# Swin attention in steps of four window tiles: small score products on parts of the array, keys placed by transfers, softmax in place

**Profiler page.** One profiled execution on the slowest core, in us unless ns is written; L12 is line 12 of the kernel. 1 busy time (PEld: TensorE's weight loads), 2 busy tenths in 40 slices (PEclk: granted clock), 3 DMA queues, 4 the chain that ended last, 5 costly groups with the idle time before them and its releaser, 6 DMA issues.

```text
span 935.4 us, 20160 instructions; the slowest of 8 cores (930.4 to 935.4 us)
## 1 busy us (share of the span) xinstructions
PE 871.4 (93%) x7678; PEld 474.5 (51%) x7678; DVE 612.9 (66%) x1104; ACT 602.0 (64%) x1190; POOL 387.0 (41%) x464
## 2 busy tenths in 40 slices
PE   6989999999899999899899899999989988989995
PEld 3446666643466666444753574484467443333332
DVE  4458888964688889638573674666367455766563
ACT  2466766687666666775777667777666764446552
POOL 2078778720878888203430060051015001345453
PEclk9899999999999999999999999999999997999997
DMA  3150000000000000002000000000000000000000
GB/s 76 20 160 2 2 2 2 2 2 1 2 3 2 3 2 2 2 1 56 1 1 1 2 1 1 1 2 1 0 2 1 1 1 1 9 9 10 18 10 17
DMA packets 16980, 10.09 MB, mean 11 GB/s; under 512 B 14965, under 2 KB 15605, under 8 KB 16726
## 3 DMA queue, kind: packets, MB, share of 16 engines
q1 hardware_dynamic: 16494, 8.71, 3.8%
q10 hardware_dynamic: 392, 0.09, 0.0%
HBM read 7.04 MB, written 1.61 MB: 9 GB/s over the span
## 4 chain that ended last, share of the span: by engine, by line
PE 82%; DVE 6%; ACT 6%; issue 2%; POOL 2%; DMA 1%; SPq 0%; POOLq 0%; DVEq 0%; ACTq 0%
PE bank L680 10%; PE bank L230 8%; PE bank L388 8%; PE bank L378 7%; PE bank L1601 5%; PE bank L1582 5%; PE bank L688 5%; PE bank L744 4%; PE bank L1151 3%; PE bank L1162 2%; PE bank L1065 2%; PE bank L727 2%; PE bank L749 2%; PE bank L1140 2%; PE bank L1282 2%
## 5 line engine op out<-in xcount | busy, mean ns | idle before, releaser
L875 POOL TENSOR_TENSOR ssb<-ssb,smax 128x392 f32<-128x392 f32 x128 | 107.8, 843 | 53.8 <-DVE smax L834 53.8
L763 ACT ACTIVATE prob<-ssb 128x392 f32<-128x392 f32 x128 | 69.0, 539 | 92.6 <-POOL ssb L875 90.5
L680 PE MATMUL bank<-kbd,qbd 128*128 128x392 f32 x256 | 118.9, 549 | 3.1 <-issue 3.0
L870 POOL TENSOR_TENSOR kbd<-ksb,headmask 128x392 f32<-128x392 f32 x128 | 108.4, 848 | 0.9 <-ACT ksb L804 0.9
L249 ACT ACTIVATE rs<-bank,rows 128x396 f32<-128x396 f32 (+1 forms) x128 | 74.3, 591 | 53.5 <-PE bank L230 49.8
L230 PE MATMUL bank<-KS,spread 128*128 128x396 f32 (+1 forms) x240 | 100.6, 544 | 8.2 <-ACT KS L243 2.8
L1242 POOL TENSOR_TENSOR qs<-raw,qm 99x512 f32<-99x512 f32 x16 | 17.2, 1077 | 207.3 <-DVE qm L1212 207.3
L1630 ACT ACTIVATE hid<-bank,mv 128x396 f32<-128x396 f32 x128 | 68.6, 588 | 52.2 <-PE bank L1582 52.0
L848 DVE RECIPROCAL rcp<-bank 128x196 f32<-128x196 f32 x64 | 88.3, 1380 | 17.4 <-PE bank L749 16.8
L1678 POOL TENSOR_TENSOR pos<-pos 128x396 f32<-128x396 f32 x56 | 57.6, 1029 | 66.6 <-DVE pos L1664 66.3
L688 PEld LDWEIGHTS bank<-ident,prob 128*128 128x128 f32 x512 | 63.4, 141 | 40.9 <-issue 23.0
(11 more groups left out here) (224 smaller groups left out, 1723.8 us busy)
## 6 DMA issues: line engine op xcount, KB each, us to landing
lw<-in_lin_w SPq DMA_DIRECT2D x4, 512.0 KB, 10.2
pos<-in_positions SPq DMA_DIRECT2D x1, 1584.0 KB, 10.6
out<-raw SPq DMA_DIRECT2D x14, 99.0 KB
tw<-in_tok_w SPq DMA_DIRECT2D x2, 512.0 KB, 4.5
rel<-in_rpb_rev SPq DMA_DIRECT2D x49, 3.1 KB, 2.5
mw<-in_moe_w SPq DMA_DIRECT2D x1, 520.0 KB
w1f<-in_moe_w SPq DMA_DIRECT2D x1, 512.0 KB
KS<-in_patches SPq DMA_DIRECT2D x1, 392.0 KB, 5.5
```

The lines of the kernel that those rows point to most:

```text
L680: pe.matmul(banks[1 + i % 2][:, 0:HEADS * WIN], qbd[:, (i // NW) % 2, i % NW, :], kbd[:, i % 4, :, :], start=True, stop=True).then_inc(sa[ ...
L870: pool.tensor_tensor(kbd[:, g % 4, :, :], k.unsqueeze(1).broadcast_to([P, HEADS, WIN]), headmask[:, :].unsqueeze(2).broadcast_to([P, HEADS ...
L875: pool.tensor_tensor(ssb[:, i % 3, :, :], ssb[:, i % 3, :, :], smax[:, i % 3, :].unsqueeze(2).broadcast_to([P, HEADS, WIN]), ALU.subtract) ...
```

**Timings so far.**

- time, median of 3 runs: 938.79 us (938.26 to 939.06)
- the profiled execution's own time: 937.43 us
- its span on the slowest core (core 6): 935.4 us
- TensorE busy: 871.4 us (93%), 7678 matmul records
- VectorE / ScalarE / GpSimd busy: 612.9 / 602.0 / 387.0 us
- chain that ended last: TensorE 82%, VectorE 6%, ScalarE 6%
- spans of the cores: 930.4 to 935.4 us, granted clock 0.976 to 0.983

**Task.**

```python
def _swin_block(x, p, shift, rpi, amask):
    h = _layernorm(x, p['n1g'], p['n1b']).reshape(B, H, W, C)
    if shift > 0:
        h = jnp.roll(h, (-shift, -shift), axis=(1, 2))
    xw = _window_partition(h)
    qkv = (xw @ p['qkv_w'].T + p['qkv_b']).reshape(B_, N, 3, NH, HD).transpose(2, 0, 3, 1, 4)
    q, k, v = (qkv[0], qkv[1], qkv[2])
    attn = jnp.einsum('bhnd,bhmd->bhnm', q * SCALE, k)
    attn = attn + p['rpb'][rpi].transpose(2, 0, 1)[None]
    # shift > 0: attn + amask of the window
    attn = jax.nn.softmax(attn, axis=-1)
    o = jnp.einsum('bhnm,bhmd->bhnd', attn, v).transpose(0, 2, 1, 3).reshape(B_, N, C)
    o = o @ p['proj_w'].T + p['proj_b']
    # windows put back, rolled back, added to x; then the feed-forward part
```

**Patch.**

- A step takes four tiles. Scores are sixteen products a step, of 32 rows (four heads of an image in a row quarter) by 64 columns (49 queries of a window), 4 heads x 49 keys long, into four banks held as one set; VectorE scales and biases all four banks in one instruction straight into `prob`, takes maxima in one, and GpSimd subtracts and ScalarE exponentiates there in place, in two pieces.
- One weight block holds query and key columns: for image 0 queries come out on partitions 0 to 63 and keys on 64 to 127, for image 1 the other way round. The sixteen head blocks of a strip's keys are placed in a cleared `kbd` by sixteen SBUF-to-SBUF transfers on the SyncE queue; GpSimd's masking product is gone.
- Transposes are 113x113, with a permutation that puts the two windows side by side. Values and ones of both images accumulate into the same quadrant of one output bank, so reciprocal, normalisation and projection run once for both images over 196 columns a step.
- Transposed blocks, output and values have one bank set each (before two, two and one). The first strip's projection is issued within the layer norm ahead of the pass; image 1's query and key eviction moves partly to VectorE.

```diff
-                            pe.matmul(banks[1 + i % 2][:, 0:HEADS * WIN], qbd[:, (i // NW) % 2, i % NW, :],
-                                      kbd[:, i % 4, :, :], start=True, stop=True).then_inc(sa["s"], 1)
...
-                            pool.tensor_tensor(kbd[:, g % 4, :, :], k.unsqueeze(1).broadcast_to([P, HEADS, WIN]),
-                                               headmask[:, :].unsqueeze(2).broadcast_to([P, HEADS, WIN]), ALU.mult)\
-                                .then_inc(sa["kbd"], 1)
...
-TW = {"q": 0, "k": 128, "v": 256, "w1": 384, "p": 384 + FF}
-TW["w2"] = TW["p"] + P
+TW = {"qk": 0, "v": 128, "w1": 256, "o": 256 + FF}
+TW["w2"] = TW["o"] + P
 TW_N = TW["w2"] + FF
-TV = {"g1": 0, "b1": 1, "g2": 3, "b2": 4, "p": 6, "f2": 7, "q": 8, "k": 9, "v": 10, "f1": 11}
+TV = {"g1": 0, "b1": 1, "g2": 3, "b2": 4, "o": 6, "f2": 7, "qk": 8, "v": 10, "f1": 11}
...
-            bias = sbt("bias", [P, 4, HEADS * WIN])
-            qbd = sbt("qbd", [P, 2, NW, P])
-            ksb = sbt("ksb", [P, 2, STRIP])
-            kbd = sbt("kbd", [P, 4, HEADS, WIN])
-            probT = sbt("probT", [P, 2, 4, P])
-            osb = sbt("osb", [P, 2, 2, STRIP])
-            ssb = sbt("ssb", [P, 3, HEADS, WIN])
-            smax = sbt("smax", [P, 3, HEADS])
-            prob = sbt("prob", [P, 3, HEADS, C])
-            vb = sbt("vb", [P, 8, 2, HEADS // 2, QUAD])
-            rcp = sbt("rcp", [P, 2, 4 * WIN])
+            bias = sbt("bias", [P, 4, 2, 2, QH * WIN])
+            qk = sbt("qk", [P, 2, 2, STRIP + HALF])
+            kbd = sbt("kbd", [P, 2, QH, STRIP])
+            prob = sbt("prob", [P, 2, 2, 2, 2, QH, C])
+            smax = sbt("smax", [P, 2, 2, 2, 2, QH])
+            probT = sbt("probT", [P, 2, 2, 4, 2, WIN])
+            vb = sbt("vb", [P, 2 * QW, VSTEP])
+            rcp = sbt("rcp", [P, 2, QW * WIN])
+            osb = sbt("osb", [P, 2, STRIP])
...
+            def first_projection(pe, it, norms, k):
+
+                if k == CH - 1:
+                    if it == 0:
+                        pe.wait_ge(s_fs, 2)
+                        pe.wait_ge(s_fb, 2)
+                        pe.wait_ge(s_id, 3 * 16)
+                    project(pe, it, norms, 0)
+
+            def project(pe, it, norms, s):
+
+                pe.wait_ge(s_xn, norms * CH + s + 1)
+                if s == 1:
+                    pe.wait_ge(sa["qa"], it * NW + 1)
+                    pe.wait_ge(sa["qb"], it * NW + 1)
+                elif s:
+                    pe.wait_ge(sa["add"], it * NQD + 2 * s - 2)
+                for h in range(2):
+                    last = pe.matmul(banks[h][:, 0:STRIP], tw[h * C:(h + 1) * C, it, TW["qk"]:TW["qk"] + P],
+                                     XN[h * C:(h + 1) * C, s * STRIP:(s + 1) * STRIP], start=True, stop=True)
+                last.then_inc(sa["qk"], 1)
...
+                    def scores(g):
+                        s, r = divmod(g, 2)
+                        if r == 0:
+                            pe.wait_ge(s_kb[s % 2], at("kbd", NW // 2, s // 2) * KB_DMAS * 16)
+                        if g:
+                            pe.wait_ge(sa["add"], at("add", NQD, g - 1))
+                        pe.wait_ge(sa["qa"], at("qa", NW, min((g + 2) // 2, NW - 1)))
+                        pe.wait_ge(sa["qb"], at("qb", NW, min((g + 2) // 2, NW - 1)))
+                        for pair in range(2):
+                            for w in range(2):
+                                a = (QW * r + 2 * pair + w) * WIN
+                                for h in range(2):
+                                    for f in range(2):
+                                        r0 = h * C + f * QUAD
+                                        last = pe.matmul(
+                                            banks[2 * h + f][w * C:(w + 1) * C, pair * QH * WIN:(pair + 1) * QH * WIN],
+                                            qk[r0:r0 + QUAD, s % 2, h, a:a + C], kbd[r0:r0 + QUAD, s % 2, :, a:a + WIN],
+                                            start=True, stop=True)
+                        last.then_inc(sa["s"], 1)
...
+                    def turned(g, pair):
+                        n = 2 * g + pair
+                        pe.wait_ge(sa["exp"], at("exp", NP, n))
+                        if n:
+                            pe.wait_ge(sa["tev"], at("tev", NP, n - 1))
+                        for h in range(2):
+                            for j in range(HEADS // 2):
+                                f, a = divmod(2 * j, QH)
+                                last = pe.matmul(
+                                    banks[4 + h][0:KEYS, j * KEYS:(j + 1) * KEYS],
+                                    prob[0:KEYS, g % 2, h, f, pair, a:a + 2, :].rearrange("p a m -> p (a m)")[:, 0:KEYS],
+                                    paired[:, :],
+                                    start=True, stop=True, is_transpose=True)
+                        last.then_inc(sa["t"], 1)
...
+                    def projected(s):
+                        pe.wait_ge(sa["nrm"], at("nrm", NQD, 2 * s + 1))
+                        pe.matmul(banks[6][:, 0:STRIP], tw[:, it, TW["o"]:TW["o"] + P], osb[:, s % 2, :],
+                                  start=True, stop=True).then_inc(sa["pj"], 1)
...
+                    def attended(g):
+                        o = banks[6]
+                        pe.wait_ge(sa["vev"], at("vev", NQD, g))
+                        if g:
+                            pe.wait_ge(sa["nrm"], at("nrm", NQD, g - 1))
+                        if g >= 2:
+                            pe.wait_ge(sa["pev"], at("pev", NW, g // 2 - 1))
+                        for pair in range(2):
+                            pe.wait_ge(sa["tev"], at("tev", NP, 2 * g + pair))
                             for h in range(2):
                                 for j in range(HEADS // 2):
+                                    pe.matmul(o[j * QUAD:(j + 1) * QUAD, (QW + 2 * pair) * WIN:(QW + 2 * pair + 2) * WIN],
+                                              ones_of(h), probT[0:KEYS, pair, h, j, :, :].rearrange("p w n -> p (w n)"),
+                                              start=(h == 0), stop=(h == 1))
+                            for w in range(2):
+                                n = 2 * pair + w
+                                for h in range(2):
+                                    for j in range(HEADS // 2):
+                                        last = pe.matmul(o[j * QUAD:(j + 1) * QUAD, n * WIN:(n + 1) * WIN],
+                                                         values_of(QW * g + n, h, j), probT[0:KEYS, pair, h, j, w, :],
+                                                         start=(h == 0), stop=(h == 1))
...
+                    project(pe, it, norms, 1)
+                    for i in ITERS:
+                        if i < NQD:
+                            scores(i)
+                        if 0 <= i - 2 < NQD:
+                            turned(i - 2, 1)
+                        if i >= 4 and i % 2 == 0:
+                            projected(i // 2 - 2)
+                        if 0 <= i - 1 < NQD:
+                            values(i - 1)
+                        if 0 <= i - 2 < NQD:
+                            attended(i - 2)
+                        if i % 2 and (i + 3) // 2 < NW:
+                            project(pe, it, norms, (i + 3) // 2)
+                        if i == NQD + 1:
+                            pe.wait_ge(sa["add"], at("add", NQD, NQD - 1))
+                            variances((0, 1))
+                        if i == NQD + 2:
+                            variances((2, 3))
+                        if 0 <= i - 1 < NQD:
+                            turned(i - 1, 0)
...
+                    def exponential(g, pair):
+                        act.wait_ge(sa["sub"], at("sub", NP, 2 * g + pair))
+                        v = prob[:, g % 2, :, :, pair, :, 0:WIN].rearrange("p h f a m -> p (h f) a m")
+                        act.activation(v, v, ACT.Exp).then_inc(sa["exp"], 1)
+
+                    def turned_stored(g, pair):
+                        act.wait_ge(sa["t"], at("t", NP, 2 * g + pair))
+                        if g:
+                            act.wait_ge(sa["av"], at("av", NP, 2 * g - 2 + pair))
+                        act.activation(probT[0:KEYS, pair, :, :, :, :].rearrange("p h j w n -> p h j (w n)"),
+                                       psum[0:KEYS, 4:6, 0:HEADS // 2 * KEYS]
+                                       .rearrange("p h (j n) -> p h j n", j=HEADS // 2)[:, :, :, 0:2 * WIN], ACT.Copy).then_inc(sa["tev"], 1)
+
+                    def values_stored(g):
+                        act.wait_ge(sa["v"], at("v", NQD, g))
+                        if g >= 2:
+                            act.wait_ge(sa["av"], at("av", NP, 2 * g - 3))
+                        for e in range(2):
+                            o = vb[e * C:(e + 1) * C, QW * (g % 2):QW * (g % 2) + QW, :]\
```

(148 more changed lines are left out.)

314 lines of the change are left out of this document (88 added, 226 removed).

**Forecast.** TensorE was taken to bound the second attention, 141 us a pass. Steps of 6.7 us give 107, 34 less; about 5 and 3 us given back leave 26 a pass, 52 in all: 887 us, 80% range 866 to 915.

**After the run.** Faster: a run takes 4.6% less time than it did.

The new kernel takes 895.39 us (median of four runs, 894.09 to 898.39) against 938.79 us for the kernel before: ratio 0.9543, 95% interval 0.9512 to 0.9574, about 43 us less. It was forecast at 887 us, 866 to 915. The profiled execution has a span of 894.3 us, for 935.4 before.

The account below looks back on a forecast made before the run.

Parts of the forecast that it names:

- TensorE sets the pace, 8.8 us for four tiles: Second attention: TensorE busy 129.45 of 130 us, 2.2 us a tile, 8.8 for four, 141 us a pass.
- Scores of four tiles fall from 3.4 to about 1.0 us: TensorE's score products: sixteen small ones overlap on the array, a gain of 2.4 us a step.
- Transposes, sums, values and V keep their counts and nearly their sizes: TensorE's other attention work: counts unchanged and sizes nearly so, with no gain put on it.
- The projection of queries and keys in row halves: TensorE's query and key projection: row halves gain 0.3 us a step more.
- 6.1 us of TensorE a step and 0.6 us of waits, 6.7 in all: Attention step: 6.1 us of TensorE, plus 0.6 of waits from single bank sets, gives 6.7 us, 107 a pass.
- The first scores about 3 us later: Pass start: key transfers, queued behind weight loads in the first pass, delay the first scores by about 3 us.
- The way from the last scores to the last residual about 5 us longer: End of each pass: longer pieces lengthen this way by about 5 us.
- The sum: Both attention passes: net gain 26 us a pass, 52 us in all, giving 887 us.
- The 34: Attention pass: 107 us at 6.7 us a step, 34 less than now, before the losses at start and end.
- The way to slower: Attention steps: no overlap (scores 5.2 us) and 2 us of waits; step over 11 us, kernel about 990; slower 0.05.

**Why the prediction was right, and where its terms were off.**

**The main cause is shown.** The scores of four tiles went from whole-array products to sixteen small ones that overlap on parts of the array, and that shortened the work of TensorE, which had no idle time. With the small products put back to four whole-array products and all else kept, the kernel took 938.4 us, the time before the change (938.8). But it is not the sole condition. With the score product cut to a quarter in the old kernel, and VectorE's and GpSimd's instructions left as they were, only about 10 us were gained (928.0 us): a tile took 2.06 us for 2.19, and VectorE was busy 91% of it. And the rest of the change is worth something too. With whole-array products in the new kernel a step of four tiles took 7.81 us, for 8.77 in the old kernel and 6.44 with the small ones. That rest brings 0.96 us a step, 31 us in all, and the later start and the longer end of each pass use them up; the small products bring the 1.37 us a step, 44 us in all, that are left as gain.

**"TensorE sets the pace, 8.8 us for four tiles."** Right: it was busy 129.45 of 130 us in the old kernel's second pass, and four tiles took 8.77 us.

**"Scores of four tiles fall from 3.4 to about 1.0 us."** Right in kind: 32 records of 323 ns each, 10 us one after the other, take 0.92 us. Off in the other term: from one start to the next, waits taken off, the four products cost TensorE 3.05 us in the old kernel and the small ones 0.94, so the relief was 2.1 us and not 2.4 (four whole-array products in a row, put back in the new kernel, ran in 2.8). The Trainium skill, "TensorEngine Tiling (Array Packing)", Key Properties, says that different tiles can load weights and multiply in parallel, and its list of Available Configurations has eight places for tiles of 32 rows by 64 columns; the trace agrees that such products overlap, with its 0.92 us.

**"Transposes, sums, values and V keep their counts and nearly their sizes."** Not for sums and values. Counted in the same way, they fell from 1.92 to 1.53 us per four tiles, while transposes (2.03 to 1.92) and V (0.61 to 0.65) stayed about as they were. The forecast had nothing for this. The projection of queries and keys in row halves went from 0.76 to 0.34 us a step, about the 0.3 forecast.

**"6.1 us of TensorE a step and 0.6 us of waits, 6.7 in all."** Measured 6.44 us: TensorE's rows show 5.77 us of work (57.71 / 10) and 0.67 of waits. The smaller relief of the scores and the unforeseen one of sums and values went opposite ways. VectorE came out as predicted: 1.79 and 1.79 us for the two passes over the scores and one reciprocal of 1.37, 5.49 us a step in all for 5.6.

**"The first scores about 3 us later."** This is the mis-sized term. They came 10.1 us later in pass 1 (65.23 against 55.13 us), after 16.4 us in which TensorE did 1.3 us of work. The prediction saw one cause, the queue behind the weight loads, and not the other: one queue issues a strip's sixteen transfers in a row, 0.67 us each, 10.7 us in all, before the last can land. Transfers in two pieces, with the same bytes, cut the time from the first issue to the first scores of pass 2 from 11.9 to 2.9 us and the kernel by 13 us, to 882.7; in pass 1 the weight loads then held the keys nearly as long. The loads moved behind the first keys, with sixteen transfers, brought the first scores 3.9 us earlier and gained nothing in all (897.0 us), as TensorE lost 4 us in gaps that no view explains while those loads landed; both together gave 870.8 us. So the placing of the keys and the loads ahead of them cost 24.6 us of what the change could have gained. By the medians of the eight cores 13.4 of them lie in pass 1 and 10.5 in pass 2, part of it in steady steps (6.44 against 6.16 us with two transfers).

**"The way from the last scores to the last residual about 5 us longer."** It grew by 8.4 us, from 10.9 (190.19 to 201.09) to 19.3 (160.67 to 179.94), and to the start of the feed-forward part by 8.8. This too was sized too low. Part of it is the mark: the last scores are those of one tile before and of four tiles after. No run took the rest apart.

**The sum.** Forecast were 34 - 5 - 3 = 26 us a pass; measured were 20.7 in pass 1 on the slowest core, 22.5 by the medians of the eight. The 34 stand for 64 tiles against sixteen steps. At the measured paces those give 16 x (8.77 - 6.44) = 37.3 us, 3.3 more than forecast, and the two ends of the pass took back 16.6 us, 8.6 more than forecast. The better steady part hid some of the misses at the ends: the 887 us were 8 us too low, and that they were no further off is in part luck.

**The way to slower**, that small products would not overlap and single bank sets would add 2 us of waits a step, did not come: they overlap, and all waits of TensorE together are 0.67 us a step. Its sizes do not fit together either. Sixteen products of half of 0.85 us are 6.8 us and not 5.2, and even 6.1 - 1.0 + 5.2 + 2 is 12.3 us a step, which over 32 steps would be far above the 990 us that it named.

**Open:** TensorE's granted clock was 0.67 and 0.69 of full in the first 25 us after either wait, and half of full at the end of the wait in pass 1. Eleven idle products ahead of the keys ended 11 us too early in pass 1; in pass 2 they ended 3.6 us early, the granted clock was full up to the first scores and 0.55 in the next 8.6 us, and the second score group was slow again. So the price of the low clock isn't known. Even with two transfers and the loads moved, the first three score groups took 1.61 us each.

**What to carry to other kernels.**

Small products that leave most of the array idle can be packed beside one another, but the step gets shorter only as far as the next engine lets it. Price both, and batch the other engines' work in the same move: shorter scores alone gave about 10 us here, and the rest of the change without them gave 31 us in the steps and lost them again at the ends of the passes. When data is rearranged by many small transfers, multiply their count by the issue time of one on its queue, not their bytes by a bandwidth, and look at where a pipeline starts, where nothing covers them. Of two waits that run side by side, removing one shows little until the other is gone too: here 0.8 and 3.9 us at the first scores of pass 1 alone, 13.8 together.

**What the runs showed of the hardware.**

- One transfer of 8 partitions of 1568 bytes, SBUF to SBUF, held the issuing queue for 0.62 us (median 625 ns of 256), and one of 64 partitions for 0.59 us (median 594 of 32): between these two sizes the price of issue hardly changed. Landing took 2.2 us from issue (median) for 98 KB, and up to 9.8 us behind 3.6 MB of loads on the same queue. The Trainium skill, "DMA: Bandwidth & Descriptors", Anatomy of one DMA, gives a fixed cost of about 2.0 us a transfer for the GpSimd path and says it is dominated by completion latency, not setup; the single landing here is near that figure on another queue, but for sixteen in a row the issue decided.
- Thirty-two score records at 32 rows by 64 columns ran in 0.92 us at full clock (323 ns each) and in 1.61 us at the lower one, half of it (granted clock 1.00 and 0.50).
- A maximum over 392 columns took VectorE 561 ns and one over 1568 took 1786 ns, so four short ones took 2.24 us and one long 1.79. If time grows evenly with columns between them, about 0.15 us of each is a fixed cost (an estimate from these two).
